# Attention of a fused block: contraction split 128+64 instead of 96+96, with the 64-row products two at a time

### What is the reference?

```
def _L0_attn_ref(x, w_qkv, w_proj, b_proj, temperature):   # x: layernorm(h), (32, 48, 192)
    qkv = (x @ w_qkv).reshape(b, n, 3, h, d)                # h = 12, d = 16
    q, k, v = jnp.moveaxis(qkv, 2, 0)                       # then (b, h, n, d)
    attn = jnp.einsum('bhnd,bhmd->bhnm', q, k) * SCALE
    attn = attn * (1.0 - temperature[None] * eye)
    attn = jax.nn.softmax(attn, axis=-1)
    out = jnp.einsum('bhnm,bhmd->bhnd', attn, v)
    return out.transpose(0, 2, 1, 3).reshape(b, n, c) @ w_proj + b_proj
```

### What does the change do?

- The normalized features are stored as 192 plus a second copy of the last 64, and transposed as 128 + (64 twice, on partitions 0 to 63 and 64 to 127). The weights lie the same way, so products over the last 64 features can use either half of the array's rows, and the kernel issues them in pairs, one on each half.
- Values are projected for two steps at a time, into the free part of the two banks of the queries, and copied out for both at once.
- Most keys are masked by VectorE straight out of PSUM, as one operation for two steps; ScalarE copies the remaining third, which GpSimd masks.
- Probabilities are transposed and used one step later, with four buffers for them instead of two; the transposes of the feed-forward weights are spread over the first steps.

```diff
-B_QK, B_QK2, B_S, B_V, B_PT, B_O = 0, 1, 2, 4, 5, 7
+B_QA, B_QB, B_K, B_S, B_PT, B_O = 0, 1, 4, 2, 5, 7
+TURNED_AT = (3, 6, 12)
...
-        wqkv = sb("wqkv", [EC, C2, 3 * E])
+        wqkv = sb("wqkv", [P, C2, 3 * E + P])
...
         def normalize(t):
-            nc.vector.tensor_scalar(hn[:, t], h[:, t], mv[:, t, 0:1], rstd[:, t:t + 1],
-                                    ALU.subtract, ALU.mult).then_inc(hn_ready, 1)
+            for lo, at in ((P, E), (0, 0)):
+                last = nc.vector.tensor_scalar(hn[:, t, at:at + E - lo], h[:, t, lo:E], mv[:, t, 0:1], rstd[:, t:t + 1], ALU.subtract, ALU.mult)
+            last.then_inc(hn_ready, 1)
 
         def turn(pe, t, n):
...
-                last = nc.tensor.transpose(ps[0:EC, n % 3, c * P:(c + 1) * P], hn[:, t, c * EC:(c + 1) * EC], ident[:, :])
+                last = nc.tensor.transpose(ps[:, n % 3, c * P:(c + 1) * P], hn[:, t, c * P:(c + 1) * P], ident[:, :])
...
# GpSimd
-            def own_keys(i, buf):
-                pool.wait_ge(kc_ready, 2 * (i + 2 - buf))
-                gp.tensor_tensor(ks_ab[:, buf], k_ab[:, buf].unsqueeze(2).broadcast_to([P, 2, 4, NTOK]), own,
-                                 ALU.mult).then_inc(k_ready, 1)
-                if buf == 0:
-                    gp.tensor_tensor(ks_c, k_c.unsqueeze(2).broadcast_to([P, 2, 4, NTOK]), own,
-                                     ALU.mult).then_inc(k_last, 2)
+            def own_keys(i):
+                pool.wait_ge(kc_ready, i + 2)
+                gp.tensor_tensor(ks_c[:, i // 2 % 2], k_c.unsqueeze(2).broadcast_to([P, 2, 4, NTOK]),
+                                 own_head[:, :].unsqueeze(1).unsqueeze(3).broadcast_to([P, 2, 4, NTOK]), ALU.mult).then_inc(k_last, 2)
...
# ScalarE
             def q_copy(i):
+                act.wait_ge(proj_ps, i + 2)
...
+                for b in range(2):
+                    a.copy(k_c[KPAD * b:KPAD * b + KPAD], ps[KPAD:P, B_Q[b], 4 * NTOK:6 * NTOK].rearrange("p (m k) -> p m k", m=2)).then_inc(kc_ready, 1)
+                a.mul(q_ab[:, gp, 0:4 * NTOK], ps[:, B_QA, 0:4 * NTOK], SCALE).then_inc(q_ready, 2)
+                for b in range(2):
+                    a.mul(q_c[KPAD * b:KPAD * b + KPAD, gp, 0:2 * NTOK], ps[0:KPAD, B_Q[b], 4 * NTOK:6 * NTOK], SCALE).then_inc(q_ready, 1)
+            def v_copy(i):
+                act.wait_ge(pv_ps, i + 2)
...
-                        a.copy(vb[KPAD * eo:KPAD * eo + KPAD, buf, :, m, eo, 0:D],
-                               ps[KPAD * m:KPAD * m + KPAD, B_V, 0:E].rearrange(
-                                   "p (j e d) -> p j e d", e=2, d=D)[:, :, eo]).then_inc(v_ready, 1)
+                        a.copy(vb[KPAD * eo:KPAD * eo + KPAD, i // 2 % 2, :, :, m, eo, 0:D],
+                               ps[KPAD * m:KPAD * m + KPAD, B_QA:B_QB + 1, 6 * NTOK:6 * NTOK + E].rearrange(
+                                   "p b (j e d) -> p b j e d", e=2, d=D)[:, :, :, eo]).then_inc(v_ready, 1)
...
             def step(i, buf):
+                if buf == 0:
+                    if exists(i - 4):
+                        aot_copy(i - 4)
+                    if exists(i - 3):
+                        pt_copy(i - 3, 1 - buf)
+                    if exists(i):
+                        exp(i, buf)
+                    if exists(i + 2):
+                        q_copy(i + 2)
...
+                else:
...
+                    if exists(i):
+                        v_copy(i - 1)
+                    if exists(i):
+                        exp(i, buf)
...
# VectorE
             def k_copy(i):
-                v.tensor_copy(k_ab, ps[:, B_QK2, 2 * EC:2 * EC + 4 * NTOK].rearrange("p (b m k) -> p b m k", b=2, m=2)).then_inc(kc_ready, 2)
-                for b in range(2):
-                    at = 2 * EC + 2 * NTOK * b
-                    v.tensor_copy(k_c[KPAD * b:KPAD * b + KPAD], ps[KPAD:P, B_QK, at:at + 2 * NTOK].rearrange("p (m k) -> p m k", m=2)).then_inc(kc_ready, 1)
+                v.tensor_tensor(ks_ab[:, i // 2 % 2], ps[:, B_K, 0:4 * NTOK].rearrange("p (m k) -> p m k", m=4).unsqueeze(2).broadcast_to([P, 4, 4, NTOK]),
+                                own_head[:, :].unsqueeze(1).unsqueeze(3).broadcast_to([P, 4, 4, NTOK]), ALU.mult).then_inc(k_ready, 2)
...
# TensorE
+            def images(half, c, i, n):
+                rows = slice(0, P) if c == 0 else slice(half, half + REST_E)
+                return hnt[rows, c, i * 2 * KPAD:i * 2 * KPAD + n * KPAD].rearrange("p (m k) -> p m k", m=n)[:, :, 0:NTOK]
...
             def project(i):
                 if later(i, 2):
                     pe.wait_ge(q_ready, 2 * i)
-                for m, (bank, at) in enumerate(((B_QK, 0), (B_QK, 2 * EC), (B_QK2, 2 * EC))):
-                    for c in range(C2):
-                        last = mm(ps[:, bank, at:at + 2 * EC], wqkv[:, c, m * P:(m + 1) * P],
-                                  hnt[:, c, i * 2 * KPAD:(i + 2) * 2 * KPAD].rearrange("p (m k) -> p m k", m=4)[:, :, 0:NTOK],
-                                  start=(c == 0), stop=(c == 1))
+                    pe.wait_ge(kc_ready, i)
+                    pe.wait_ge(k_ready, i)
+                if later(i, 4):
+                    pe.wait_ge(v_ready, 2 * i - 4)
+                for c in range(C2):
+                    for b, at in enumerate((0, AT_K)):
+                        mm(ps[:, (B_QA, B_K)[b], 0:4 * NTOK], weights(REST_E * b, c, at, P), images(REST_E * b, c, i, 4),
+                           start=(c == 0), stop=(c == 1), tile_position=(REST_E * b * c, 0), skip_group_check=True)
+                    for b in range(2):
+                        last = mm(ps[:, B_Q[b], 4 * NTOK:6 * NTOK], weights(REST_E * b, c, AT_QK, P), images(REST_E * b, c, i + b, 2),
+                                  start=(c == 0 and b == 1), stop=(c == 1), tile_position=(REST_E * b * c, 0), skip_group_check=True)
                 last.then_inc(proj_ps, 2)
 
-            def project_values(i, buf):
-                if later(i, 1):
-                    pe.wait_ge(v_ready, 4 * i)
+            def project_values(i):
+                ahead = min(i + 4, NI)
+                pe.wait_ge(q_ready, 2 * ahead)
+                pe.wait_ge(kc_ready, ahead)
+                if later(i, 2):
+                    pe.wait_ge(v_ready, 2 * i)
                 for c in range(C2):
-                    last = mm(ps[:, B_V, 0:E], hnt[:, c, i * 2 * KPAD:(i + 1) * 2 * KPAD], wqkv[:, c, 2 * E:3 * E], start=(c == 0), stop=(c == 1))
-                last.then_inc(pv_ps, 1)
+                    for b in range(2):
+                        rows = slice(0, P) if c == 0 else slice(REST_E * b, REST_E * b + REST_E)
+                        last = mm(ps[:, B_Q[b], 6 * NTOK:6 * NTOK + E], hnt[rows, c, (i + b) * 2 * KPAD:(i + b + 1) * 2 * KPAD],
+                                  weights(REST_E * b, c, AT_V, E), start=(c == 0), stop=(c == 1),
+                                  tile_position=(REST_E * b * c, 0), skip_group_check=True)
+                last.then_inc(pv_ps, 2)
...
             def step(i, buf):
-                if exists(i + 2) and buf == 0:
-                    project(i + 2)
...
-                if exists(i + 1):
-                    scores(i + 1, 1 - buf)
-                if exists(i):
-                    project_values(i, buf)
...
-                if exists(i - 2):
-                    values(i - 2, buf)
-                if exists(i - 1):
-                    turn_probs(i - 1, 1 - buf)
+                if buf == 0:
...
+                    if exists(i + 2):
+                        project(i + 2)
+                    if exists(i + 1):
+                        scores(i + 1, 1 - buf)
...
+                    if exists(i - 3):
+                        values(i - 3, 1 - buf)
+                    if exists(i - 2):
+                        turn_probs(i - 2, buf)
+                else:
...
+                    if exists(i):
+                        project_values(i - 1)
+                    if exists(i + 1):
+                        scores(i + 1, 1 - buf)
...
```

More of the change, by code:

```diff
@@ L49 @@
 KPAD = 64
+REST_E = E - P
 SCALE = D ** -0.5
@@ L84 @@
 OUT_BANKS = (3, 7)
-B_QK, B_QK2, B_S, B_V, B_PT, B_O = 0, 1, 2, 4, 5, 7
+B_QA, B_QB, B_K, B_S, B_PT, B_O = 0, 1, 4, 2, 5, 7
+B_Q = (B_QA, B_QB)
+AT_K, AT_V, AT_QK = E, 2 * E, 3 * E
 def later(i, n):
@@ L175, in build @@
         hnt_mem = sb("hnt_mem", [P, C2 * NB * KPAD])
-        hnt = hnt_mem[0:EC, :].rearrange("p (c n) -> p c n", c=C2)
-        wqkv = sb("wqkv", [EC, C2, 3 * E])
+        hnt = hnt_mem[:, :].rearrange("p (c n) -> p c n", c=C2)
+        wqkv = sb("wqkv", [P, C2, 3 * E + P])
         wp = sb("wp", [EC, C2, E])
         bp = sb("bp", [P, E])
-        q_ab = sb("q_ab", [P, 4 * NTOK + KPAD - NTOK])
-        q_c = sb("q_c", [P, 2 * NTOK + KPAD - NTOK])
-        vb = sb("vb", [P, 2, PAIRS, 2, 2, D])
+        q_ab = sb("q_ab", [P, 2, 4 * NTOK + KPAD - NTOK])
+        q_c = sb("q_c", [P, 2, 2 * NTOK + KPAD - NTOK])
+        vb = sb("vb", [P, 2, 2, PAIRS, 2, 2, D])
         at_sm = 2 * HEADS * NTOK
```

(157 more changed lines are left out.)

42 lines of the change are left out of this document (17 added, 25 removed).

### Where does the old version spend its time?

How to read it: one execution, slowest core, us unless ns; L and a number is a source line. 1 busy time by engine, 2 the same in 40 slices (tenths; PEclk the granted TensorE clock), 3 DMA queues, 4 the chain that set the end, 5 groups by cost and what they waited for, 6 DMA issues and landing times.

```text
span 158.9 us, 3887 instructions
## 1 busy us (share of the span) xinstructions
PE 142.9 (90%) x1424; PEld 112.8 (71%) x1424; DVE 107.9 (68%) x290; ACT 88.2 (56%) x237; POOL 100.8 (63%) x130
## 2 busy tenths in 40 slices
PE   7999889999976699899999999999978999789970
PEld 5199556799756576778787878787757997549570
DVE  6515999997997267485858595859840589993530
ACT  0032996844341627767677676767797043794820
POOL 7961999526371497979898888889870000249551
PEclk9999999999999999999999999999999999999999
DMA  3999999400000000000000000000000000000024
GB/s 60 334 281 248 267 296 309 103 2 0 0 0 4 2 0 0 0 4 2 0 4 0 4 0 6 0 4 0 4 0 0 4 0 2 0 0 6 2 101 198
DMA packets 4934, 8.93 MB, mean 56 GB/s; under 512 B 1489, under 2 KB 2546, under 8 KB 4914
## 3 DMA queue, kind: packets, MB, share of 16 engines
q1 hardware_dynamic: 4050, 6.71, 14.8%
q10 hardware_dynamic: 816, 1.78, 4.0%
q0 software_dynamic: 48, 0.20, 0.3%
HBM read 7.50 MB, written 1.18 MB: 55 GB/s over the span
## 4 chain that ended last, share of the span: by engine, by line
PE 56%; DVE 29%; ACT 5%; POOL 4%; issue 4%; DVEq 0%; ACTq 0%; POOLq 0%
PE ps L1226 10%; PE ps L1252 8%; PE ps L1235 8%; PE ps L1261 7%; PE ps L1127 5%; PE ps L1275 5%; PE ps L1356 4%; DVE ps L874 3%; PE ps L1369 3%; PE ps L1137 3%; DVE hn_mem L424 3%; DVE stats L1019 2%; DVE junk L857 2%; DVE hn_mem L863 2%; DVE stats L417 2%
## 5 line engine op out<-in xcount | busy, mean ns | idle before, releaser
L1127 PE MATMUL ps<-ones 128*128 128x128 f32 x138 | 20.9, 307 | 1.0 <-POOL ones L481 1.0
L1127 PEld LDWEIGHTS ps<-ones 128*128 128x128 f32 x138 | 19.4, 219 | 3.0 <-issue 1.6
L569 POOL TENSOR_TENSOR wa_mem<-wa_mem,own_head 128x384 f32<-128x384 f32 x16 | 13.2, 826 | 11.5 <-DVE wa_mem L964 11.5
L598 POOL TENSOR_TENSOR h<-h,cb 128x192 f32<-128x192 f32 x12 | 6.7, 588 | 21.0 <-DVE qb L1050 21.0
L559 POOL TENSOR_TENSOR pr<-pr,rs 128x576 f32<-128x576 f32 x16 | 18.5, 1154 | 1.2 <-DVE rs L984 1.2
L552 POOL TENSOR_TENSOR wa_mem<-wa_mem,mx 128x576 f32<-128x576 f32 x16 | 18.4, 1151 | 1.1 <-DVE mx L976 1.1
L701 ACT COPY vb<-ps 64x96 f32<-64x96 f32 x64 | 15.0, 234 | 6.6 <-PE ps L1275 5.2
L1226 PE MATMUL ps<-hnt_mem,wqkv 96*128 96x192 f32 x96 | 17.0, 327 | 0.0
L970 DVE TENSOR_TENSOR wa_mem<-ps,dmask 128x576 f32<-128x576 f32 x16 | 12.1, 754 | 6.1 <-PE ps L1252 5.9
L1226 PEld LDWEIGHTS ps<-hnt_mem,wqkv 96*128 96x128 f32 x96 | 15.4, 190 | 0.3 <-issue 0.3
L1235 PE MATMUL ps<-wqkv,hnt_mem 96*128 96x192 f32 x64 | 14.7, 352 | 0.3 <-ACT vb L701 0.3
(11 more groups left out here) (165 smaller groups left out, 293.2 us busy)
## 6 DMA issues: line engine op xcount, KB each, us to landing
wa_mem<-in_L_tok_W SPq DMA_DIRECT2D x14, 108.0 KB, 7.0
h<-in_txt SPq DMA_DIRECT2D x1, 768.0 KB, 8.8
wa_mem<-in_L_tok_W ACTq DMA_DIRECT2D x6, 108.0 KB, 8.0
w1i<-in_L_ffn_W SPq DMA_DIRECT2D x1, 576.0 KB, 8.2
w2i<-in_L_ffn_W SPq DMA_DIRECT2D x1, 576.0 KB, 8.9
out_h<-wa_mem SPq DMA_DIRECT2D x3, 192.0 KB, 2.5
wa_mem<-in_L_tok_W SPq DMA_DIRECT2D x7, 72.0 KB, 7.5
xs_mem<-in_x ACTq DMA_DIRECT2D x1, 432.0 KB, 5.8
```

The source lines that it names most:

```text
L569: gp.tensor_tensor(ks_ab[:, buf], k_ab[:, buf].unsqueeze(2).broadcast_to([P, 2, 4, NTOK]), own, ALU.mult).then_inc(k_ready, 1)
L1127: mm(ps[:, bank, 0:P], ones[:, :], ones[:, :], start=True, stop=True)
```

### What were the times without the change?

| what the page shows | value |
|---|---|
| profiled execution: its time; its span | 160.68 us; 158.9 us |
| busy: PE, PEld, DVE, ACT, POOL | 142.9, 112.8, 107.9, 88.2, 100.8 us |
| chain that ended last: PE, DVE, ACT, POOL | 56%, 29%, 5%, 4% |
| its PE lines: 1226 (queries, keys), 1252 (scores), 1235 (values' projection), 1261 (turn), 1275 (values) | 10%, 8%, 8%, 7%, 5% |
| mask (L970), row maximum (L976), row sum (L982) on VectorE, each, x16 | 754, 753, 744 ns |
| division (L559) on GpSimd, x16 | 1154 ns |
| masked keys (L569) on GpSimd, 128x384, x16 | 826 ns |
| copies of values (L701) on ScalarE, 64x96, x64 | 234 ns |
| granted TensorE clock | full in all 40 slices |

### What happened to the run time?

The kernel now needs 1.9% more time.

The changed kernel took a median of 163.94 us (163.11 to 166.81, 12 runs), the kernel before 161.19 us (160.09 to 165.19, 12 runs beside it). The ratio is 1.0186, with a 95% interval of 1.0159 to 1.0213: slower beyond the noise, whether by more or by less than 2% is not settled, where 158 us was forecast. The profiled execution took 164.0 us, its span is 162.1 us.

A forecast was written before the change was run, and what follows sets the result against it. The prediction took TensorE to set the attention's pace, with a new wait for ScalarE's copies holding two steps at 7.1 us. Sum: 163.8 - 5.6 (loop) - 2 (start and end) + 2 (normalization), about 158.2; predicted 158.0 us, range 153.5 to 162.5.

The forecast's parts named there:

- The sum: Whole kernel: 163.8 - 5.6 - 2 + 2, about 158.2 us; predicted 158.0 us.
- The rival given for slower: Attention: 64-row pairs with all 128 columns do not overlap, TensorE gains nothing, normalizations and new wait stay; 166.5 us; slower: 0.09.
- The loop's pace: Attention loop: two steps take 7.1 us instead of 7.84, with TensorE alone needing 6.8.
- a wait for ScalarE's copies: Attention loop: values' projection waits for the queries' copies, behind the exp on ScalarE; 7.1 us from one projection to the next.
- the projection of queries and keys: Attention, TensorE: 4.5 units if the pairs overlap, 1.46 us instead of 1.95, 0.5 less.
- The values' projection: Attention, TensorE: three units and overhead, about 1.2 us instead of 2 x 0.85, 0.5 less.
- The gain was multiplied by eight pairs: Attention: every one of eight pairs of steps gains 0.7 us, 8 x 0.7 = 5.6 us.
- earlier first scores: Attention's start: first scores no longer wait for two key maskings on GpSimd; start and end together gain about 2 us.
- The second normalization: VectorE, on the chain: a second normalization of 64 columns per tile, about 0.19 us each, 11 of them, 2 us lost.
- The end: Attention's end: last values no longer wait for ScalarE's copies; start and end together gain about 2 us.

### Why was the prediction wrong?

**The main cause.** The change stores the last 64 normalized features twice, and it does so with a second instruction per tile on VectorE, in a stretch where TensorE waits for VectorE. The attention is eight pairs of steps, each opened by a projection of queries and keys. The first of these projections came 4.3 us later (18.41 us behind the variance of the text tiles, a mark at 36.4 us in both traces, for 14.10), more than the 2.8 us that the shorter loop gave back. With only this stretch put into the kernel before, the first projection came 3.7 us later and nothing behind it moved. With one normalization per tile alone, the changed kernel took 162.3 us, 1.007 of the kernel before; with five instead of ten products of ones (products issued only to keep TensorE's clock up) and the waits of TensorE filled as well, 159.4 us, 0.991 (0.989 to 0.993).

**The sum started too high.** It began at 163.8 us, and the kernel before took 161.19 in 12 runs. So the change itself was missed by more than the time: 5.6 us faster forecast, 2.75 us slower measured. The rival given for slower, 64-row pairs that do not overlap, 166.5 us, is not what happened: the loop became faster.

**The loop's pace was forecast right, 7.1 us for two steps, by a wrong reason.** Measured is 7.13; that the two agree is luck. The forecast had TensorE at 6.8 and a wait for ScalarE's copies on top. In the loop there is no such wait: TensorE is busy without a gap. What was mis-sized is the projection of queries and keys, 1.46 forecast and 1.80 measured. The 64-row pairs overlap only in part: they took 0.53 + 0.20 us, where full overlap makes 0.49 and none 0.98. And the half-size products over 128 rows took 0.42 for 0.325. The values' projection was right (1.18 for 1.2).

**The gain was multiplied by eight pairs, and it came in four.** That is the step that cost most: 8 x 0.7 = 5.6 us forecast, 2.83 measured from the fourth projection to the eighth. The forecast read one pair of steps and took all eight to be like it. In the kernel before, TensorE works without a gap only from the third projection on:
```profile
63.27 1.16 POOL pr L559
...
64.47 0.88 PE ps L1261 x6
65.35 1.95 PE ps L1226 x12
```
The first two pairs (50.48 to 65.35 us) are a pipeline that fills, paced by softmax and copies; a shorter product gained nothing there, 15.12 us for 14.87. The third pair could have gained: it took 7.83 us before, 8.24 in the changed kernel with a fallen clock, and 7.02 with the waits filled and the clock up. The eighth belongs to the end, which became longer.

**The start: earlier first scores forecast, no gain measured.** The first scores did come earlier behind the first projection, 3.64 us for 4.93, since they wait for one masking of keys on GpSimd instead of two. But here the wait for ScalarE's copies, which the forecast had put into the loop, does exist: TensorE stands 1.59 us ahead of the values' projection. More work in ScalarE's line follows it, ahead of the third projection:
```profile
63.92 0.25 ACT q_c L705
...
64.21 1.47 PE ps L1279 x8
65.70 0.31 ACT vb L714
...
67.05 0.68 ACT xs_mem L722
67.76 1.50 ACT w2t L691 x6
...
69.30 0.67 PE ps L1340 x6
69.97 0.90 PE ps L1262 x4
```
These are the copies of the queries, the values' projection, the copies of the values, the exp, and the copies of the feed-forward weights, which the change has spread over the first steps.

**The second normalization: 2 us forecast, 3.3 us measured.** The forecast took 0.19 us, an operation on 64 columns whose scalar is a constant, 11 times. There are 12, and this one takes its mean and factor from memory, one per partition. No record of it is under 0.30 us, but the next operation starts before it ends: where GpSimd is idle, it pushes the next one back by 0.22 us. Eight of them cost 5.32 - 3.51 = 1.81 us, the last two 1.11 - 0.67 = 0.44. The two in between cost 1.99 - 0.94 = 1.05 us, because they and the wide ones beside them meet GpSimd. Groups of VectorE's normalizations in the changed kernel, 46.6 to 48.6 us, where GpSimd adds biases (busy us, mean ns):
```profile
L436 DVE TENSOR_SCALAR hn_mem<-h,mv,rstd 128x192 f32<-128x192 f32 x2 | 1.3, 671 | 0.0
L436 DVE TENSOR_SCALAR hn_mem<-h,mv,rstd 128x64 f32<-128x64 f32 x2 | 0.9, 446 | 0.0
```
and from 51.0 to 52.8 us, where it does not:
```profile
L436 DVE TENSOR_SCALAR hn_mem<-h,mv,rstd 128x192 f32<-128x192 f32 x2 | 0.7, 373 | 0.0
L436 DVE TENSOR_SCALAR hn_mem<-h,mv,rstd 128x64 f32<-128x64 f32 x2 | 0.6, 310 | 0.3 <-POOL rstd L561 0.3
```
Of the two of 64 columns beside GpSimd one took 314 ns and one 577. All six of 192 columns in this kernel that began beside one of GpSimd's additions ended 0.12 us behind the end of that addition, so the addition set their end. The Trainium skill, in "SBUF — State Buffer", section "SBUF: two separate sides", says that VectorE, in its modes with two ports, and GpSimd take turns at one pair of ports. The trace agrees that one waits for the other (671 for 373 ns, with ends tied to the addition's); it does not show which ports were held.

**The clock was not in the forecast at all.** With VectorE later, TensorE stood from 44.5 to 47.6 us, the granted clock fell to 0.50 (1.2 GHz) and was back at 1.00 (2.4 GHz) from 53.5 us, and ten products of ones ran 4.3 us instead of 2.4, with the last transposes behind them: with the gap filled and nothing else changed, that stretch became 0.4 to 1.0 us shorter. The change had raised these products from six to ten; at 0.43 us each, six would have ended at about 51.8 us, ahead of VectorE's tile at 52.0 (an estimate from the row of the ten; no run shows it). The same again at the attention's start: TensorE was busy for 4.71 of the 8 us ahead of the third projection, where it was 6.85 of 8 in the kernel before, the clock was 0.57 from 70 to 74 us, and the third projection to the fourth took 8.24 us; with the waits filled, 7.02. Together 1.6 to 2.2 us, in stretches where the forecast counted on a gain. The Trainium skill says of this clock, in "TensorE: Matmul & The Clock Gate", section "What's actually happening", that "the default state is throttled, and activity releases the throttle"; the trace agrees in so far as the clock was at 0.50 behind the wait and at 1.00 again once TensorE had worked on without a gap.

**The end: a gain forecast (2 us for start and end together), a loss of 1.05 us measured, and its cause is open in part.** From the last projection to the output projection it took 19.64 us, before 18.59. In the trace three rounds of copy and values, 2.07 us apart, follow the last exp where before there were two, and the last exp stands behind 1.3 us of copies. Putting that exp ahead of the copies moved it by 1.0 us and the end not at all (19.84 for 19.64 us). Turning the probabilities one step earlier again made the loop slower, 7.58 us for two steps, and the end, 20.8 us with a fallen clock, not shorter. That the extra step of the drain is the cause is therefore read from the trace, not shown by a run.

### What carries over to other kernels?

Multiply the gain of a loop only by the rounds in which the chain of waits runs through the engine that you relieve; filling and draining have other limits. Before you give an engine extra work "once, ahead of the loop", look who waits for it there: work on that chain costs its full length, and where it makes TensorE wait, a fallen clock can come on top. Products that only keep the clock up stand in TensorE's line like any others: put them into the waits, and count them so that they end before the wait does.

### What did the runs show that was not expected?

- With one normalization per tile alone, the clock was 0.50 (1.2 GHz) from 66 to 70 us. Ahead of that TensorE had been busy 2.66 of the 4 us from 58 to 62 us, its longest wait 1.6 us, from 60.7 to 62.2. In the kernel before it was busy 3.48 of those 4 us, and the clock stayed at 1.00.
- Two float32 products with the identity, one for each half of the partitions, cost 0.37 us per tile, where a transpose of 128 by 128 takes 0.11 (four in 0.44 us): the product runs as two records each, the transpose as one.
- On VectorE a normalization of 64 columns pushes the next operation back by 0.22 us, one of 192 columns by 0.29 (their records last 0.30 and 0.37 us): a third of the columns for three quarters of the price.
